# Gathering one expert's rows for all batches, with transposes and modulation per expert in two alternating banks

## The diff under test

A gather now brings the 32 rows of one expert for all four batches. The row indices come from products of their own into another bank, and the batch's row offset, one per partition, is added. The transposes go expert by expert into two banks: even experts into one, modulated on ScalarE, odd ones into the other, modulated on VectorE. The transpose of expert e + 1 stands ahead of expert e's products. Filler products (`unread`) all stand ahead of the first transpose. Ahead of the loop VectorE makes the one-hot matrices of one group instead of two, and two units instead of three are scattered early (`EARLY`).

```diff
-        picked, at = over(gate_z, 0, F32, NG, B, D)
-        picked_t, at = over(gate_z, at, F32, 2, G, B, CAPACITY)
+        picked, at = over(gate_z, 0, F32, E, D)
+        picked_t, at = over(gate_z, at, F32, SLOTS, B, CAPACITY)
...
+        row_bank, ptr_bank = bank[2], (bank[0], bank[7])
...
-            for t in range(NG * B):
+            for e in range(E):
                 pool.indirect_dma_start(
-                    out=picked[:, t // B, t % B, :], out_offset=None, in_=norm_rows,
-                    in_offset=bass.IndirectOffsetOnAxis(ap=slot_row[:, t:t + 1], axis=0),
-                ).then_inc(picked_first[t] if t < B else picked_in[t // B], 16)
+                    out=picked[:, e, :], out_offset=None, in_=norm_rows,
+                    in_offset=bass.IndirectOffsetOnAxis(ap=slot_row[:, e:e + 1], axis=0),
+                ).then_inc(picked_in[e], 16)
...
+            def chosen_even(e):
+
+                act.wait_ge(ptr_done, e + 1)
+                if e >= SLOTS:
+                    act.wait_ge(ffn_mm, e - SLOTS + 1)
                 for b in range(B):
...
+                    ins = act.activation(picked_t[:, e % SLOTS, b, :], ptr_bank[0][:, b * CAPACITY:(b + 1) * CAPACITY],
                                          ACT.Identity, scale=mod_b[:, 1, b:b + 1], bias=mod_b[:, 0, b:b + 1])
-                ins.then_inc(pickt_ready, 1)
+                ins.then_inc(pickt_even, 1)
...
-            chosen_norm(0)
+            chosen_even(0)
             for e in range(E):
                 g, q = e // G, e % G
+                if e % 2 == 1 and e + 1 < E:
+                    chosen_even(e + 1)
                 act.wait_ge(ffn_mm, e + 1)
...
+                if what == 0:
+                    for b in range(B):
+                        ins = pe.matmul(row_bank[32 * b:32 * b + 32, 0:E], src[:, :],
+                                        ident[:, 32 * b:32 * b + E], start=True, stop=True)
+                    ins.then_inc(rows_mm, 1)
...
+            def pick_transpose(e):
+                pe.wait_ge(picked_in[e], 16)
+                if e >= 2:
+                    pe.wait_ge(pickt_odd if e % 2 else pickt_even, e // 2)
+                elif e == 1:
+                    pe.wait_ge(slots_ready, 2)
+                pe.transpose(ptr_bank[e % 2][:, 0:P], picked[:, e, :], ident[:, :]).then_inc(ptr_done, 1)
...
-            EARLY, AHEAD = 3, 6
-            first_transposes()
+            EARLY, AHEAD = 2, 6
+            unread(ffn_bank[1], W)
+            unread(ffn_bank[1], W)
+            pick_transpose(0)
             for e in range(E):
                 g, q, s = e // G, e % G, e % SLOTS
+                if e + 1 < E:
+                    pick_transpose(e + 1)
                 pe.wait_ge(in_expert[s], 32 * (e // SLOTS + 1))
-                pe.wait_ge(pickt_ready, g + 1)
+                pe.wait_ge(pickt_odd if e % 2 else pickt_even, e // 2 + 1)
...
-                if q == NEXT_ROWS[g]:
-                    pick_transposes(g + 1)
...
+            dve.tensor_scalar(slot_row[:, :], row_bank[:, 0:E], batch_row[:, 0:1], None, ALU.add
+                              ).then_inc(slots_ready, 1)
...
-            HOTS_FIRST = 2
+            for b in range(B):
+                one_hot(0, b)
+
+            def chosen_odd(e):
+
+                dve.wait_ge(ptr_done, e + 1)
+                if e >= SLOTS:
+                    dve.wait_ge(ffn_mm, e - SLOTS + 1)
+                for b in range(B):
+                    ins = dve.tensor_scalar(picked_t[:, e % SLOTS, b, :],
+                                            ptr_bank[1][:, b * CAPACITY:(b + 1) * CAPACITY],
+                                            mod_b[:, 1, b:b + 1], mod_b[:, 0, b:b + 1], ALU.mult, ALU.add)
+                ins.then_inc(pickt_odd, 1)
...
             for e in range(E):
                 g, q = e // G, e % G
+                if e % 2 == 0:
+                    chosen_odd(e + 1)
                 dve.wait_ge(silu_g_ready, e + 1)
...
-                if e < B * (NG - HOTS_FIRST):
-                    one_hot(HOTS_FIRST + e // B, e % B)
+                if e < B * (NG - 1):
+                    one_hot(1 + e // B, e % B)
```

More of the change, by code:

```diff
@@ L83, in adaln_block @@
         minus_half = sb("minus_half", [P, STEPS])
-        batch_row = sb("batch_row", [P, NG, B])
+        batch_row = sb("batch_row", [P, 1])
+        batch_lane = sb("batch_lane", [P, 1], I32)
         select_last = sb("select_last", [S, P])
@@ L178, in adaln_block @@
         slot_at = sb("slot_at", [P, 2, NG * B])
-        slot_row = sb("slot_row", [P, NG * B], U32)
+        slot_row = sb("slot_row", [P, E], U32)
         def over(base, at, dt, *shape):
@@ L247, in adaln_block @@
         slots_mm, slots_ready = sem("slots_mm"), sem("slots_ready")
-        picked_first = [sem(f"picked_first{b}") for b in range(B)]
-        picked_in = [None] + [sem(f"picked_in{g}") for g in range(1, NG)]
-        ptr_done, pickt_ready = sem("ptr_done"), sem("pickt_ready")
+        picked_in = [sem(f"picked_in{e}") for e in range(E)]
+        ptr_done, pickt_even, pickt_odd = sem("ptr_done"), sem("pickt_even"), sem("pickt_odd")
+        rows_mm, lane_ready = sem("rows_mm"), sem("lane_ready")
         ffn_mm, silu_g_ready, hidden_ready = sem("ffn_mm"), sem("silu_g_ready"), sem("hidden_ready")
@@ L269, in adaln_block @@
             "p a (q m t) -> p a q m t", q=2, m=M)
-        ptr_bank, slot_bank, ffn_bank, eout_bank = bank[0], (bank[1], bank[7]), bank[1:4], bank[4]
-        ptr_first = (bank[0], bank[4], bank[5], bank[6])
+        slot_bank, ffn_bank, eout_bank = (bank[1], bank[7]), bank[1:4], bank[4]
         scatter_bank = bank[5:8] + bank[1:4] + [bank[0], bank[4]]
         last_banks = (scatter_bank[UNITS - 1], scatter_bank[0])
+        row_bank, ptr_bank = bank[2], (bank[0], bank[7])
         FIRST_RSTD = [1, 2, 4, 6]
@@ L282, in adaln_block @@
         H_READY = [[1, None]] + [[2 * b, 2 * b + 1] for b in range(1, B)]
-        NEXT_ROWS = (2, 1, 1, None)
         POW = (0, 5, 8)
@@ L446, in _ @@
                       allow_small_or_imprecise_dtypes=True).then_inc(const_ready, 1)
-            pool.iota(batch_row[:, :, :], pattern=[[0, NG], [L, B]], base=0, channel_multiplier=0,
-                      allow_small_or_imprecise_dtypes=True).then_inc(const_ready, 1)
+            pool.iota(batch_lane[:, :], pattern=[[0, 1]], base=0, channel_multiplier=1).then_inc(const_ready, 1)
             pool.iota(lane[:, :], pattern=[[0, 1]], base=0, channel_multiplier=1).then_inc(const_ready, 1)
@@ L657, in _ @@
             act.activation(table_call[:, :], cond_s[:, 0:1], ACT.Silu)
[L659 to L664, removed]
-                for b in range(B):
[L666 to L671, removed]
+            def chosen_even(e):
+                act.wait_ge(ptr_done, e + 1)
+                if e >= SLOTS:
+                    act.wait_ge(ffn_mm, e - SLOTS + 1)
+                for b in range(B):
+                    ins = act.activation(picked_t[:, e % SLOTS, b, :], ptr_bank[0][:, b * CAPACITY:(b + 1) * CAPACITY],
                                          ACT.Identity, scale=mod_b[:, 1, b:b + 1], bias=mod_b[:, 0, b:b + 1])
-                ins.then_inc(pickt_ready, 1)
+                ins.then_inc(pickt_even, 1)
             def part(g, i):
@@ L698, in _ @@
                     part(g - 2, q + 1)
-                if q == NEXT_ROWS[g]:
-                    chosen_norm(g + 1)
             part(NG - 2, 1)
@@ L1022, in _ @@
                         ins = pe.matmul(ffn_bank[e % FFN_BUFS][:, (half * FH + f) * P:(half * FH + f + 1) * P],
-                                        experts[:, s, at:at + P], picked_t[:, g % 2, q], start=True,
+                                        experts[:, s, at:at + P], picked_t[:, s], start=True,
                                         stop=True)
                 ins.then_inc(ffn_mm, 1)
-                if q == NEXT_ROWS[g]:
-                    pick_transposes(g + 1)
                 if q == 1 and g >= 1:
@@ L1264, in _ @@
             order.after(dve.tensor_scalar(lane[:, :], lane[:, :], E, None, ALU.bitwise_and))
+            order.after(dve.tensor_scalar(batch_lane[:, :], batch_lane[:, :], P - 2 * E, None, ALU.bitwise_and))
             order.after(dve.tensor_scalar(half_start[:, :], lane[:, :], float(L // 2 // E), None, ALU.mult))
+            dve.tensor_scalar(batch_row[:, :], batch_lane[:, :], float(L // (2 * E)), None, ALU.mult
+                              ).then_inc(lane_ready, 1)
             dve.wait_ge(logits_mm, 1)
@@ L1296, in _, with one_hot @@
             merged_at.then_inc(merged, 1)
[L1297 to L1301, removed]
+            dve.wait_ge(rows_mm, 1)
+            dve.wait_ge(lane_ready, 1)
+            dve.tensor_scalar(slot_row[:, :], row_bank[:, 0:E], batch_row[:, 0:1], None, ALU.add
+                              ).then_inc(slots_ready, 1)
             dve.wait_ge(merged, 1)
             dve.tensor_scalar(neg_max[:, 1:2], neg_max[:, 1:2], -1.0, None, ALU.mult).then_inc(max_ready, 1)
```

(11 more changed lines are left out.)

## What the kernel has to compute

```python
h = _layernorm(x, axis=-1) * (1 + cb) + sb          # x: 4 x 1024 x 128
router_logits = silu(h @ router_w1) @ router_w2     # 16 experts
expert_probs = softmax(router_logits.transpose(0, 2, 1), axis=-1)   # over 1024 tokens
expert_weights, token_indices = top_k(expert_probs, 32)   # of each expert and batch
expert_weights = expert_weights / (expert_weights.sum(-1, keepdims=True) + 1e-09)
expert_inputs = vmap(lambda h, i: h[i])(h, token_indices)           # 4, 16, 32, 128
gate = silu(einsum('becd,edf->becf', expert_inputs, w1))            # w1, w2: 16, 128, 256
value = einsum('becd,edf->becf', expert_inputs, w2)
expert_out = einsum('becf,efd->becd', gate * value, w3)
weighted = expert_out * expert_weights[..., None]
x = x + gb * vmap(combine)(token_indices, weighted)   # combine: scatter-add over tokens
```

## Baseline

| what | value |
|---|---|
| median of 3 runs | 211.64 us (211.54 to 212.65) |
| profiled execution: time / span | 212.17 us / 210.4 us |
| TensorE products, busy | 163.6 us (78%) |
| VectorE, busy | 150.9 us (72%) |
| ScalarE, busy | 110.1 us (52%) |
| GpSimd, busy | 110.7 us (53%) |
| gathers (L475) | 16, 16.9 us busy, landing 2.6 us after issue |
| granted clock of TensorE, mean | 0.878 |

### One profiled run, no edit

One profiled execution on the slowest core, in us unless ns is written; L12 is line 12 of the kernel. 1 busy time (PEld: TensorE's weight loads), 2 busy tenths in 40 slices (PEclk: granted clock), 3 DMA queues, 4 the chain that ended last, 5 costly groups with the idle time before them and its releaser, 6 DMA issues.

```text
span 210.4 us, 4079 instructions
## 1 busy us (share of the span) xinstructions
PE 163.6 (78%) x1430; PEld 118.8 (56%) x1430; DVE 150.9 (72%) x412; ACT 110.1 (52%) x246; POOL 110.7 (53%) x127
## 2 busy tenths in 40 slices
PE   0757199499439989989999997730389699999994
PEld 0442155245126438639997785200248599999994
DVE  4699997799499688896699987669596654332162
ACT  2376069689518747545077998813332455542200
POOL 4584739997951900039399996100377755424200
PEclk9995569859958999995799999996557999999999
DMA  5988800000000000000011211200014556300064
GB/s 156 329 241 254 240 0 2 0 3 0 2 0 0 0 2 3 0 0 3 0 50 55 83 68 53 100 0 0 12 50 123 170 134 198 122 3 5 0 234 168
DMA packets 12195, 15.04 MB, mean 71 GB/s; under 512 B 2192, under 2 KB 9104, under 8 KB 12176
## 3 DMA queue, kind: packets, MB, share of 16 engines
q1 hardware_dynamic: 11664, 13.75, 20.2%
q0 software_dynamic: 512, 1.05, 1.9%
HBM read 10.59 MB, written 4.19 MB: 70 GB/s over the span
## 4 chain that ended last, share of the span: by engine, by line
PE 38%; POOL 23%; DVE 22%; issue 7%; ACT 4%; DMA 3%; SPq 1%; POOLq 0%; DVEq 0%; ACTq 0%
PE bank L1003 10%; DVE xn L1092 7%; POOL rstd L377 6%; POOL gate_z L475 6%; PE bank L1022 5%; PE bank L923 5%; PE bank L988 4%; POOL hs L423 3%; DVE st L1076 3%; PE bank L895 2%; POOL hs L421 2%; DMA y<-in_w_mod 2%; PE bank L841 2%; DVE conv L1109 2%; PE bank L909 2%
## 5 line engine op out<-in xcount | busy, mean ns | idle before, releaser
L1109 DVE SCALAR_TENSOR_TENSOR conv<-u,vec,conv 128x1024 f32<-128x1024 f32 x24 | 32.5, 1355 | 2.2 <-ACT conv L583 1.7
L377 POOL TENSOR_TENSOR rstd<-var,minus_half 128x8 f32<-128x8 f32 (+1 forms) x16 | 22.4, 1402 | 14.5 <-DVE var L1084 8.4
L475 POOL DMA_INDIRECT gate_z<-norm_rows,slot_row x16 | 16.9, 1056 | 22.4 <-DVE slot_row L1299 17.8
L1092 DVE TENSOR_SCALAR xn<-hs,neg_mean,rstd 128x128 f32<-128x128 f32 x32 | 17.7, 624 | 7.3 <-POOL rstd L377 7.3
L1003 PE MATMUL bank<-gate_z,conv 128*128 128x128 bf16 x384 | 21.9, 219 | 0.0
L1003 PEld LDWEIGHTS bank<-gate_z,conv 128*128 128x128 bf16 x384 | 21.6, 98 | 0.2 <-issue 0.2
L813 PE MATMUL bank<-xn_t,win_t 128*128 128x512 f32 x32 | 20.2, 745 | 0.0
L799 PE MATMUL bank<-ident,xn 128*128 128x128 f32 x32 | 7.3, 378 | 15.2 <-DVE xn L1092 15.2
L923 PE MATMUL bank<-wout_g,y 128*128 128x128 f32 x128 | 18.0, 299 | 0.1
L1022 PE MATMUL bank<-gate_z,experts 128*128 128x128 f32 x128 | 16.9, 290 | 0.8 <-issue 0.8
L923 PEld LDWEIGHTS bank<-wout_g,y 128*128 128x128 f32 x128 | 16.6, 209 | 1.6 <-issue 0.5
(11 more groups left out here) (204 smaller groups left out, 359.8 us busy)
## 6 DMA issues: line engine op xcount, KB each, us to landing
experts<-in_w SPq DMA_DIRECT2D x48, 128.0 KB, 2.8
norm_rows<-xhat SPq DMA_DIRECT2D x8, 256.0 KB, 2.0
out<-hs SPq DMA_DIRECT2D x7, 256.0 KB, 2.5
xs<-in_x SPq DMA_DIRECT2D x3, 512.0 KB, 6.4
xs<-in_x SPq DMA_DIRECT2D x2, 256.0 KB, 3.2
y<-in_w_mod SPq DMA_DIRECT2D x1, 384.0 KB, 4.5
win_t<-in_w_in_t SPq DMA_DIRECT2D x1, 256.0 KB, 6.7
gate_z<-norm_rows,slot_row POOLq DMA_INDIRECT x16, 2.6
```

The source lines that it names most:

```text
L377: ins = pool.tensor_tensor(r, var[:, kind, b, j0:j0 + n], minus_half[:, 0:n], ALU.pow)
L475: pool.indirect_dma_start(out=picked[:, t // B, t % B, :], out_offset=None, in_=norm_rows, in_offset=bass.IndirectOffsetOnAxis(ap=slot_row ...
L1092: ins = dve.tensor_scalar(xn[:, j, :], hs[:, b, j, :], neg_mean[:, 1, b, j:j + 1], rstd[:, 1, b, j:j + 1], ALU.add, ALU.mult)
L1109: dve.scalar_tensor_tensor(out=acc, in0=u[:, m, HALO - s:HALO - s + STEPS, :], scalar=conv_w[:, CONV_TAPS * (m + 1) - 1 - s:CONV_TAPS * (m ...
```

## A guess before measuring

The prediction took TensorE to set the end from about 168 us, with waits for gathers before that. Minus 2.4, minus 1 and plus 5 us, some of it hidden, made plus 1.2: 212.8 us, range 208.8 to 214.8.

## On the chip

Run time went up by 2.6%.

The changed kernel takes 216.75 us (median; 216.48 to 217.65) against 211.59 us for the kernel before, measured beside it: a ratio of 1.0257, 95% interval 1.0216 to 1.0298. It is slower, by about 5.2 us. The profiled execution took 216.91 us, with a span of 215.1 us (212.17 and 210.4 before).

A forecast was written before the change was run, and what follows sets the result against it.

The forecast's parts named there:

- The chain through VectorE: In the loop, an odd expert's modulation stands behind the earlier odd expert's silu, product and one-hot; with hops about 2.3 us.
- The size of the waits: TensorE before odd experts: about 1.1 us idle in three pairs in full, an estimated 5 us in all.
- half or nothing: TensorE's wait before an odd expert where the experts' output product or a scatter lies between, against about 1.1 us in full.
- Some of it hidden: Part of the summed minus 2.4, minus 1 and plus 5 us was taken as hidden, giving plus 1.2 us.
- minus 2.4, minus 1 and plus 5 us: Gather waits removed from 160 us, first expert faster at a sooner raised clock, and TensorE's added waits for VectorE.
- What the change takes away: TensorE's idle 2.4 us from 160 us, mostly gather waits, and about 1 us on the first expert through the clock.
- the 1 us foreseen: At the first expert, about 1 us won if the filler products ahead of the first transpose raise the clock sooner.
- The other side that I named: In the loop VectorE keeps up, TensorE is saturated from 158 us, about 208.8 us; faster in general was given 0.28.

## Looking back

### Why the prediction was right in its direction and wrong in its size

**What the change cost, and by what.** The change makes the kernel 5.2 us slower (216.75 against 211.59 us). The main cause is a place in VectorE's order: an odd expert's modulation stands behind the earlier odd expert's product and one-hot, and TensorE waits for it, 6.72 us over the experts 3 to 15. With the same work, but the modulation ahead of the product and the one-hot (or, where an output product lies between, ahead of its weighting), the kernel took 212.85 us (1.0032 of the kernel before, where the change gave 1.0257). From the first gather to TensorE's last product, 4.50 of the 4.73 us that the change adds were gone.

**The chain through VectorE: right.** The prediction named it: end of an odd expert, silu 0.38, product 0.42, one-hot 0.75, four small operations, next odd expert. The trace shows these links in this order. With the one-hots left out of the loop (the scatter then reads the first group's), the kernel took 214.03 us, and the waits before experts 3, 5 and 9 fell by 0.66, 0.82 and 0.66 us, and not where an output product lies between.

**The size of the waits: wrong, the step that failed.** The prediction put about 1.1 us before three odd experts, "half or nothing" elsewhere, and 5 us in all. Measured are 7.25 us: 3.78 before the three (experts 3, 5 and 9), 2.94 before experts 7, 11, 13 and 15, and 0.53 before expert 2, which waits for ScalarE's modulation. Two terms were too small. The four operations were put at 0.55 us, on the idea that operations of 0.24 us overlap well; they took 0.96. With one copy of 0.28 us in their place (scale and shift of odd experts left out) the kernel took 211.79 us, and the waits fell to 2.89 us, so this length alone carries over half of them (the shares of length and order overlap and don't add up). And where an output product lies between, the wait is not half: 0.91 us before experts 7 and 11 and 1.02 before expert 15. VectorE then weights that product's result (1.1 us) ahead of the modulation, a link that the prediction left out.

**"Some of it hidden": wrong.** The terms minus 2.4, minus 1 and plus 5 us add up to plus 1.6; the prediction made plus 1.2 of them, on the idea that some of the waits would be hidden. Nothing was hidden: these waits stand on TensorE itself, and the stretch grew by more than the terms as measured add up to (below).

**What the change takes away: right.** The 2.4 us of waits in the loop are gone (before, TensorE waited 1.66 us for gathers and 0.75 for the modulation of a group behind them), and no gather lies on the chain any more. The first expert runs at the higher clock: from its start to its silu it takes 1.16 us at a granted clock of 1.00 (2.4 GHz), before 2.03 us at 0.50 (1.2 GHz), and it starts 0.35 us earlier; the filler products of 3.78 us stood just ahead. That is the 1 us foreseen. Together, from the traces: -0.35 - 0.87 - 2.4 + 7.25 = 3.6 us, of 4.73.

**The remaining 1.1 us** is a term that the prediction lacked. It lies in TensorE's own busy time: from the first expert's start to the last product TensorE is busy for 47.24 us before and 47.48 after, though the first expert takes 0.87 us less. The trace shows a cost of the right kind and size, but no run isolates it: an expert's eight products take 1.13 us after a wait and 0.89 us behind another expert, and with the change nine of 16 experts start after a wait. Experts 2 to 15 take 8 x 1.13 + 6 x 0.89 = 14.4 us in this way; at the pace of ten experts before (9.57 us) they would take an estimated 13.4. Two units instead of three scattered early can't matter much, by the chain (no run tests it): the products move behind the loop in the same number, and the third unit could have filled only the 0.10 us before expert 13.

**The other side that I named** (VectorE keeps up, 208.8 us) didn't come even where VectorE was put in order. (Its 208.8 us is the profiled execution's 212.17 less 2.4 and 1; from the median of 211.64, from which the forecast itself was reckoned, it would be 208.2.) The reordered kernel still has 1.57 us of waits before odd experts and 1.16 before even ones, 0.48 of them before expert 4; and its ratio, 1.0032 (0.9996 to 1.0069), doesn't tell it from the kernel before. In its trace the gain at the gathers and at the first expert is paid back by these waits and by TensorE's busy time, 47.50 us, as long as in the changed kernel. Gathers by expert with transposes and modulation in groups took 212.84 us, 1.0048 (1.0000 to 1.0096) of the kernel before, which is not clear of it either. Its first expert started 1.15 us later after the first gather, but TensorE then waited for the twelfth gather as before, so that this delay was absorbed.

The Trainium skill, "Perfetto Trace Analysis", section "Optimizing Scalar/DVE Operations", says that where these engines aren't saturated but cause bubbles on others, smaller instructions may let work be done sooner. No run here shows that for the modulation. The same section of the Trainium skill says that larger operations can improve throughput where the engine is saturated. The runs fit this second sentence: VectorE was busy for 4.06 to 4.31 us of each 5 from 160 to 175 us, its four operations took 0.96 us, and with one 128x128 copy of 0.28 us in their place TensorE's waits fell from 6.72 to 2.89 us. The copy leaves out scale and shift, so it is not the same work in one piece.

### What to carry to other kernels

When work is moved to an engine that looks free, write down what stands ahead of it in that engine's order, and follow one full round of the dependency: a busy share says nothing of a place in the queue. Put what TensorE waits for next ahead of what is needed only later; here the order alone was worth 4.5 us of the profiled stretch. Cutting a wait for data into finer pieces multiplies the fixed cost of the operations that follow, so count them: four for a group became four for every expert, and four on a quarter of the elements took 1.18 us on ScalarE where four on all of them took 1.51. And before a delay is charged to the end, follow it to the next wait: the first expert's 1.15 us vanished in a wait for a gather.

### What the runs showed of the hardware that was not expected

- Four 128x32 operations of VectorE with scale and shift as one value per partition, reading a bank, took 0.96 us, one of them 0.301 us, so (0.96 - 0.301) / 3 = 0.22 us from start to start. What makes the difference to the next figure was not isolated. Three two-tensor operations of the same shape, one operand also in a bank, followed each other at about 0.10 us (148.39, 148.50 and 148.60 in the changed kernel). Four of ScalarE's 128x32 modulations took 1.18 us, four of 128x128 in the kernel with grouped transposes 1.51 us: four times the elements for 28% more time.
- TensorE's eight products of an expert cost 0.24 us more after a wait of 0.1 us or more than right behind another expert's (1.13 against 0.89), at a granted clock of 1.00 in both. The profile models the ends of products, so the split between such a wait and the products behind it is only as good as that.
